# Sums of squares for four normalisations: from the vector engine to the scalar engine's accumulator output

**Profiler page.** How to read it: one execution, slowest core, us unless ns; L and a number is a source line. 1 busy time by engine, 2 the same in 40 slices (tenths; PEclk the granted TensorE clock), 3 DMA queues, 4 the chain that set the end, 5 groups by cost and what they waited for, 6 DMA issues and landing times.

```text
span 3489.5 us, 90046 instructions
## 1 busy us (share of the span) xinstructions
PE 3103.2 (89%) x36896; PEld 2676.2 (77%) x36896; DVE 2794.5 (80%) x4768; ACT 2122.0 (61%) x4401; POOL 2345.8 (67%) x2052
## 2 busy tenths in 40 slices
PE   2475999999999999999999999999999999999987
PEld 1354788888788888878788888878788787877776
DVE  1148889897988889798988889898898979889963
ACT  1233666666666666667666666767666666766554
POOL 0177777777676777767776777767677776767700
PEclk9988999999999999999999999999999999999999
DMA  4795866849395675939576593948668493853300
GB/s 137 232 313 163 255 221 195 254 143 314 115 283 177 207 238 166 296 108 297 167 233 211 182 281 120 319 133 257 203 192 253 142 307 121 279 158 94 97 5 7
DMA packets 681990, 686.98 MB, mean 197 GB/s; under 512 B 76156, under 2 KB 599408, under 8 KB 665072
## 3 DMA queue, kind: packets, MB, share of 16 engines
q1 hardware_dynamic: 583280, 412.66, 38.3%
q0 software_dynamic: 98304, 268.57, 24.4%
HBM read 406.34 MB, written 274.73 MB: 195 GB/s over the span
## 4 chain that ended last, share of the span: by engine, by line
PE 52%; DVE 20%; ACT 11%; DMA 6%; issue 4%; POOL 4%; SPq 4%; DVEq 0%; POOLq 0%; ACTq 0%
PE hb L599 10%; PE yb L614 9%; PE st L455 7%; ACT hid L910 6%; DMA img<-x_dram 5%; PE hb L473 5%; PE xa L391 5%; DVE wbuf L1038 4%; POOL gath L368 4%; DVE kv_sb L1038 3%; PE xa L413 2%; PE xt L391 2%; PE cb L391 2%; PE cb L536 2%; PE cb L550 2%
## 5 line engine op out<-in xcount | busy, mean ns | idle before, releaser
L368 POOL DMA_INDIRECT gath<-corner_map,idx x2048 | 2345.5, 1145 | 967.9 <-issue 618.5
L1038 DVE TENSOR_TENSOR wbuf<-gath,w 128x1024 f32<-128x1024 f32 x512 | 615.6, 1223 | 153.7 <-PE st L455 87.8
L910 ACT ACTIVATE hid<-hb 128x1024 f32<-128x1024 f32 x512 | 524.8, 1025 | 245.5 <-PE hb L599 242.9
L614 PE MATMUL yb<-hid,w 128*64 128x128 f32 x8192 | 566.8, 279 | 69.8 <-ACT hid L910 51.5
L599 PE MATMUL hb<-xgT,w 64*128 64x128 f32 x8192 | 591.4, 284 | 15.5 <-ACT kv_sb L708 13.3
L599 PEld LDWEIGHTS hb<-xgT,w 64*128 64x128 f32 x8192 | 507.7, 188 | 111.2 <-issue 108.0
L614 PEld LDWEIGHTS yb<-hid,w 128*64 128x64 f32 x8192 | 443.5, 137 | 154.8 <-ACT hid L910 115.7
L391 PE MATMUL xa<-id_sb,img 128*128 128x128 f32 x2048 | 346.2, 295 | 125.0 <-DVE outb L1382 58.8
L455 PE MATMUL st<-id_sb,wbuf 128*128 128x128 f32 x3328 | 430.6, 281 | 23.1 <-DVE wbuf L1038 23.1
L708 ACT ACTIVATE rows<-xa 128x512 f32<-128x512 f32 x512 | 306.8, 599 | 204.2 <-PE xa L391 203.1
L455 PEld LDWEIGHTS st<-id_sb,wbuf 128*128 128x128 f32 x3328 | 369.2, 143 | 52.0 <-issue 26.9
(11 more groups left out here) (192 smaller groups left out, 4081.1 us busy)
## 6 DMA issues: line engine op xcount, KB each, us to landing
corner_map<-rows SPq DMA_DIRECT2D x224, 1024.0 KB
img<-x_dram SPq DMA_DIRECT2D x128, 1024.0 KB
gath<-corner_map,idx POOLq DMA_INDIRECT x2048
corner_map<-rows SPq DMA_DIRECT2D x32, 960.0 KB
out_dram<-outb SPq DMA_DIRECT2D x32, 256.0 KB
interp_sb<-interp_dram SPq DMA_DIRECT2D x1, 1024.0 KB
w<-w_dram SPq DMA_DIRECT2D x1, 512.0 KB
w<-w_dram SPq DMA_DIRECT2D x2, 252.0 KB
```

Source lines behind the costliest of these rows:

```text
L368: pool.indirect_dma_start(gath[s][:, p, :], None, corner_maps[par].rearrange("y x c -> (y x) c"), bass.IndirectOffsetOnAxis(idx[par][:, g, ...
L614: last = mm(yb[a * C:(a + 1) * C, 0:128], w2[:, e * C:(e + 1) * C], hid[:, a, n, :], start=(h == 0 and n == 0), stop=(h == 1 and n == 3))
L910: nc.scalar.activation(hid[:, :, :, :].rearrange("p a n f -> p (a n f)"), hb[:, :], ACT.Relu).then_inc(h_relu, 1)
L1038: return V.tensor_tensor(out_, a, b, op)
```

**Starting point.**

| what | value |
|---|---|
| time, median of 3 runs (lowest to highest) | 3498.13 us (3495.01 to 3501.16) |
| time of the profiled execution | 3491.26 us |
| its span | 3489.5 us |
| TensorE matmul busy (share of the span) | 3103.2 us (89%) |
| VectorE busy | 2794.5 us (80%) |
| ScalarE busy | 2122.0 us (61%) |
| GpSimd busy | 2345.8 us (67%) |
| chain of waits that ended last | PE 52%, DVE 20%, ACT 11%, DMA 6%, issue 4%, POOL 4%, SPq 4% |
| mean granted TensorE clock, 1 is full speed | 0.981 |

**Task.**

```python
h = _L0_tok_ref(x, ...)                                    # (32, 1024, 64): sampling, attention over points
h = h + _L0_attn_ref(_layernorm(h, axis=-1), ...)          # inside: rmsnorm(x, g_pre); at its end rmsnorm(out @ w_out + b_out, g_out)
h = h + _L0_ffn_ref(_layernorm(h, axis=-1), ...)           # at its end: layer norm of x + moe
return h

def _layernorm(x, axis=-1, eps=1e-05):
    m = jnp.mean(x, axis=axis, keepdims=True)
    v = jnp.var(x, axis=axis, keepdims=True)
    return (x - m) / jnp.sqrt(v + eps)

def rmsnorm(x, g):
    n = jnp.linalg.norm(x, axis=-1, keepdims=True)
    return x / jnp.maximum(n, 1e-12) * g * x.shape[-1] ** 0.5
```

**Change tried.** ScalarE squared a whole image (128x512) in one instruction, and VectorE summed the squares over the 64 channels of each tile. Now ScalarE squares tile by tile (8 instructions of 128x64), each with an accumulator output that gives the sum of its tile, and the four sums on VectorE are gone. For the second layer norm and the last one the semaphore that told ScalarE that VectorE had summed is gone too: ScalarE waits for its own squares instead. There are 32 images, so 128 such sums.

```diff
+            def square_sums(squares, src, sums, scale=1.0):
+
+                for t in range(TILES):
+                    last = nc.scalar.activation(squares[:, t, :], src[:, t, :], ACT.Square, scale=scale,
+                                                accum_out=sums[:, t:t + 1])
+                return last
...
                 act.wait_ge(cen_ready, n2 + 1)
-                square(sq[:, :, :], cen[:, :, :]).then_inc(sq_done, 1)
-                yield from idle(2)
-
-                act.wait_ge(dev_ready, n3 + 1)
+                square_sums(sq, cen, st8[:, 12, :]).then_inc(sq_done, 1)
+                yield from idle(2)
+
+                act.wait_ge(dev_ready, n2 + 1)
...
-                square(sq[:, :, :], two[:, :, 0, :])
+                square_sums(sq, two[:, :, 0, :], st8[:, 12, :])
                 copy(cen[:, :, :], two[:, :, 1, :]).then_inc(cb_emptied, 1)
...
-                act.wait_ge(dev_ready, n3 + 2)
+                act.wait_ge(dev_ready, n2 + 2)
...
                 act.wait_ge(cen_ready, n2 + 2)
-                square(sq[:, :, :], cen[:, :, :], float(C) ** -0.5).then_inc(sq_done, 1)
-                yield from idle(2)
-
-                act.wait_ge(dev_ready, n3 + 3)
+                square_sums(sq, cen, st8[:, 8, :], float(C) ** -0.5).then_inc(sq_done, 1)
+                yield from idle(2)
+
+                act.wait_ge(sq_done, n2 + 2)
...
                 act.wait_ge(y_read, i * 2 + j + 1)
-                square(fsq[:, :, :], outb[:, :, :], float(C) ** -0.5).then_inc(f_sq, 1)
-                yield from idle(2)
-
-                act.wait_ge(f_dev, i * 2 + j + 1)
+                square_sums(fsq, outb, fst[:, 1, :], float(C) ** -0.5).then_inc(f_sq, 1)
+                yield from idle(2)
+
+                act.wait_ge(f_sq, i * 2 + j + 1)
...
                 dve.wait_ge(sq_done, n2 + 1)
-                yield from link(V.reduce_sum(st8[:, 12, :], sq[:, :, :], AX))
...
                 dve.wait_ge(cb_emptied, f0 + 11)
-                yield from link(V.reduce_sum(st8[:, 12, :], sq[:, :, :], AX))
...
-                dve.wait_ge(sq_done, n2 + 2)
-                V.reduce_sum(st8[:, 8, :], sq[:, :, :], AX).then_inc(dev_ready, 1)
                 yield from idle(4)
...
                 dve.wait_ge(f_sq, i * 2 + j + 1)
-                V.reduce_sum(fst[:, 1, :], fsq[:, :, :], AX).then_inc(f_dev, 1)
```

More of the change, by code:

```diff
@@ L193, in build @@
         seed_ready = sem("seed_ready")
-        f_dev = sem("f_dev")
         xn_ready = sem("xn_ready")
@@ L807, in attention @@
                 f0 = i * (2 * CB_USES) + j * CB_USES
-                n2, n3 = i * 4 + 2 * j, i * 6 + 3 * j
+                n2 = i * 4 + 2 * j
                 banks = cb[:, :].rearrange("p (a r) -> p a r", a=2)
                 act.wait_ge(cen_ready, n2 + 1)
-                square(sq[:, :, :], cen[:, :, :]).then_inc(sq_done, 1)
+                square_sums(sq, cen, st8[:, 12, :]).then_inc(sq_done, 1)
                 yield from idle(2)
-                act.wait_ge(dev_ready, n3 + 1)
+                act.wait_ge(dev_ready, n2 + 1)
                 rsqrt_seed(st8[:, 0:2, :], st8[:, 2:4, :], st8[:, 4:6, :], st8[:, 6:8, :], LN_SCALE).then_inc(seed_ready, 1)
```

**Outcome.** The edit cost 3.2% of the run time.

| | before | after |
|---|---|---|
| time, median | 3499.64 us (3495.01 to 3502.17, 4 runs) | 3611.4 us (3607.43 to 3612.08, 4 runs) |
| span of the profiled execution | 3489.5 us | 3609.0 us |
| ScalarE busy | 2122.0 us | 2281.5 us |
| VectorE busy | 2794.5 us | 2724.7 us |
| TensorE matmul busy | 3103.2 us | 3144.0 us |

The ratio is 1.0323, with a 95% interval of 1.0306 to 1.034: 112 us slower.

The account below looks back on a forecast made before the run. The prediction took TensorE as busy most of the time, waiting briefly for ScalarE. ScalarE's addition gave +66 us, less 18 us for VectorE, +48 us in sum: forecast 3545 us, range 3466 to 3602 us.

Parts of the forecast that it names:

- The addition on ScalarE: Squares on ScalarE: eight tiles with accumulator reads add 0.37 to 2.1 us a group, middle 1.25 us, 160 us over 128 groups.
- the middle value of 1.25 us: Estimated extra ScalarE time for each group of squares, between additions of 0.37 and 2.1 us.
- From the delay to the end: ScalarE has 0.22 us to spare before keys and values; 1.03 us a group, at most 132 us, reaches TensorE; +66 us remains.
- the halving: About half of TensorE's at most 132 us delay is given back, as other engines' results are then ready: +66 us.
- VectorE's relief: 128 sums of 0.69 us removed from VectorE, 88 us; with 20% of the chain, about 18 us comes off the end.
- The strongest way to the other side: Accumulator output nearly free, about 10 us cost, half of VectorE's 88 us counts: −34 us, 3464 us; chance of faster 0.28.
- The range: 3466 to 3602 us; the upper end takes 2.1 us more a group, half of 1.9 us reaching TensorE, 122 less 18 us.

**Why the forecast was right in direction and too small.**

The main cause: the accumulator version holds ScalarE longer, TensorE waits for what stands behind it on ScalarE, and its clock falls behind some of these waits: its waits for ScalarE rose by 110 us and its busy time by 41 us. With ScalarE's part alone, VectorE still summing, the kernel took 3614.2 us, as much as with the whole change (3611.4 us). With the same occupancy put behind signals that came as early as before it took 3614.9 us, so it is the holding of ScalarE and not the later sums. How TensorE spent the span shows the two ways in which the holding cost time (one execution of each, us; the waits are the sums of the rows of the profile's waits):

| kernel | span | waits for ScalarE | all waits | busy | clock |
|---|---|---|---|---|---|
| before | 3489.5 | 178.2 | 364.4 | 3103.2 | 0.981 |
| squares tile by tile, no accumulators | 3511.1 | 216.1 | 385.6 | 3106.3 | 0.981 |
| ScalarE's part of the change alone | 3610.3 | 293.8 | 455.2 | 3134.7 | 0.971 |
| the whole change | 3609.0 | 288.0 | 445.2 | 3144.0 | 0.971 |

**The addition on ScalarE: nearly right in sum, by two errors of opposite sign.** The forecast put 1.25 us more for a group, 160 us in all. The trace after has 1.91 us for a group from SBUF against 0.51 to 0.54 us, about 1.40 us more, and 1.57 against 0.48 us for the one from PSUM: 3 x 1.40 + 1.09 = 5.3 us for an image, about 169 us for 32. But a 128x64 tile was taken at 0.11 us from start to start, from a row that read PSUM, and the three groups that read SBUF need 0.15 us a tile (1.19 us for eight without accumulators). The read of the accumulator was taken at up to 0.22 us, in the middle value of 1.25 us at 0.11 us a tile; it holds the engine for 0.09 us more a tile (0.24 less 0.15), because its 0.19 us overlap its neighbours. That the sum came within 9 us is in part luck.

The Trainium skill, "ScalarE: Activation LUTs", section "What ACT_TABLE_LOAD costs", gives an activation with immediate scale and bias 186 ns and 0.833 ns an element, and 93 ns of overlap with the next. An estimate from that page is 0.24 us for a tile of 64 and 0.146 us from start to start. The trace agrees for tiles from SBUF, with 0.24 us and 0.149 us.

**From the delay to the end: this is the step that failed.** The forecast let 132 us of the delay reach TensorE, halved that because a later TensorE would find the others' results ready, and put nothing for TensorE's clock: 66 us. ScalarE's part alone cost 121 us of span, and it has two parts. TensorE's waits rose by 91 us, not 66: those for ScalarE by 116 us, while the others fell by 25 us. So part of the delay was given back, but not half of the 132 us, and no row had been given for the half. TensorE's busy time rose by 31 us for the same matmuls, and this term was not in the sum at all.

What reaches TensorE was well sized where it can be read: at the second layer norm 1.02 us of the group's 1.40 us came through (3.39 us from one group of matmuls to another in place of 2.37), where the forecast had 1.03 us for a group, from a shorter group (1.25 us more) and less slack (0.22 us, where 0.38 us were taken in). Without the halving its own sum, 132 less 18 us, is 114 us; that this lies near the measured 112 us is luck, since VectorE's 18 us did not come and the clock is not in it.

Nor does the loss go evenly with the holding. Split into tiles without accumulators, ScalarE was held 74 us longer and the kernel took 3517.0 us, 21 us more: 38 us of the holding reached TensorE as waits for ScalarE, and its other waits fell by 17 us. That idle time of ScalarE before its next work took in the rest is likely, and not shown group by group. The accumulator reads added another 95 us of holding (169 less 74) and the time rose by 97 us (3517.0 to 3614.2). That is not the holding passed on in full: by the table, TensorE's waits rose by 70 us in this step and its busy time by 28 us. The traced execution of the split kernel has the highest clock of its eight (0.974 to 0.981), so some of the 28 us may belong to the step before.

**TensorE's clock: left out.** The granted clock fell from 0.981 to 0.971 on average, in the main at one place in each pair of images: behind two waits of 1.38 and 1.80 us it was 0.50 for some 6 us, and 16 matmuls took 2.08 instead of 1.16 us. With the whole change TensorE's busy time rose by 41 us for the same matmuls; an estimate from the means, (1 - 0.971) x 3609 less (1 - 0.981) x 3489.5, is 38 us. In eight traces of this case, before, after and six variants, the busy time goes with the clock: 3103 and 3106 us at 0.981, 3118 and 3121 at 0.977, 3128 and 3132 at 0.973, 3135 and 3144 at 0.971. The traced execution of the kernel before is at the high end of its range, 0.975 to 0.983 in 30 executions, so the usual share of the clock is somewhat less than 41 us. The clock was not held up by itself in any run: that it fell because of these waits is read from where it fell, and not tested.

**VectorE's relief: overrated.** The forecast counted 18 of its 88 us, by its 20% of the chain. Without any sum and with whole squares the kernel took 3487.8 us, 0.9972 of before, about 10 us less (1 to 18); and beside the slower ScalarE nothing of it can be seen (3611.4 us without the sums on VectorE, 3614.2 us with them).

**The strongest way to the other side**, 3464 us, asked for an accumulator output that is nearly free and for half of VectorE's 88 us. Neither came: each output is an instruction of its own, and the group held ScalarE 1.40 us longer and not 0.37; all sums together were worth about 10 us.

**The range** ended at 3602 us, for a group that costs 2.1 us more, and that end was halved too; with a group that cost less, 1.40 us, the measured time still lies above it. Two small slips change nothing: 48 us on 3498 us give 3546 us and not 3545 us, and the lower end of 3466 us leaves out the forecast's own 3464 us for the other side.

**The share of one group.** The groups' costs nearly add up: with the last norm put back the kernel took 3583.0 us, a quarter of the loss less, and with the last norm alone changed 3517.7 us, 20 us more than before; whether the 8 us between these two shares mean anything stays open, as the interval of the second reaches from 12 to 27 us.

**What to carry to other kernels.**

A reduction moved into an accumulator output costs an instruction more for every column of sums (one value in each partition). It did not pay here, where a whole-tile operation first had to be cut into eight; whether it pays where one instruction covers all that one sum needs, no run here tried. An engine that is 61% busy can still be the one that others wait for: look at the idle time in front of its next instructions, here 0.2 to 0.4 us, and take that off the delay once. Do not take off more without a row for it: here 91 of the 132 us that were left came through as waiting. When such waits grow beside TensorE, ask what the clock does behind them: here it added 31 to 41 us to TensorE's busy time.

**What the runs showed of the hardware.**

On ScalarE an accumulator output adds one ACTIVATION_READ_ACCUMULATOR of 0.19 us, which holds the engine for about 0.09 us; behind tiles that read PSUM it lasts 0.20 to 0.27 us by the trace, 0.23 us in the middle. Eight squares of 128x64 held it for 1.16 to 1.19 us from SBUF and 0.83 us from PSUM, one of 128x512 for 0.51 to 0.54 and 0.48 us: from PSUM an instruction cost about 0.04 us less, at both sizes, which is three tenths of a small one and a tenth of a large one.

TensorE's clock was at the lower of its two levels, 0.50, which is 1.2 GHz, behind waits of 1.38 and 1.80 us, and also behind a single wait of 2.50 us (with the last norm put back). Behind waits of 0.65 and 1.13 us (squares tile by tile without accumulators) it was 1.00 in 14 of 15 stretches, one in each pair of images.
